# Inverse square roots on GpSimd by a power, in place of a chain of small operations on VectorE

## The chip, the cores and the metric

The kernel runs on all eight cores of one Trainium2 chip, the same program on each core over its own stretch of tokens. The metric is the device time of the slowest core in microseconds; the time of a kernel is the median of its runs.

## What is computed

One block of single-head attention over 2048 tokens of 128 channels (softmax over the whole score matrix), and on its result a transformer of six layers, each a windowed attention with 16 heads of 64 channels and a gated feed-forward. What the change touches are the two normalisations in such a layer, cut from the reference:

```python
def l2norm(t):
    return t / jnp.maximum(jnp.linalg.norm(t, axis=-1, keepdims=True), 1e-12)
...
q = l2norm(q) * qs          # each query and key of each head
k = l2norm(k) * ksc
q = q * cos * scale + rotate_half(q) * sin * scale
k = k * cos * inv + rotate_half(k) * sin * inv
out = local_attention(q, k, v)
...
mu = x.mean(-1, keepdims=True)
var = ((x - mu) ** 2).mean(-1, keepdims=True)
xn = (x - mu) / jnp.sqrt(var + 1e-05) * g + bln
hg = xn @ W1 + b1
a, gate = jnp.split(hg, 2, -1)
return a * jax.nn.gelu(gate, approximate=False) @ W2 + b2
```

## The kernel before, in words

Each core keeps 512 tokens in four tiles of 128 and recomputes what its neighbours would have to send. Layer by layer fewer tiles are needed: `TILES` lists the pairs (layer, tile), `E` = 20 in all. The first part (up to some 130 us) is the attention block, with the folding of Wv and Wo beside it. The rest is a software pipeline over the 20 tiles, written out by hand: every engine has its own loop over rounds `n`, and in a round it works on up to four tiles of different age: projections, rotary and norms of tile n, scores, softmax and values of tile n-1, output projection and feed-forward of tile n-2, the last residual of tile n-3. The order of the calls in each loop is the order of the instructions on that engine; the engines meet only in semaphores. `need(engine, name, e)` waits until the semaphore of step `name` has counted tile e. Attention steps come in two halves of 8 heads (h = 0, 1).

In a round VectorE (DVE) does in this order: masks and maxima of the scores (`masked_scores` L1099, `score_maxima` L1108), rotary products of the queries (`rotary_queries` L1040, L1041), sums of squares per head (`query_norms` L1058, `key_norms` L1065), softmax sums (`inverse_sums` L1115, L1116), rotary products of the keys (`rotary_keys` L1050, L1051), the residual (L1123), mean and variance of the feed-forward input (`ffn_statistics` L1133, L1134). Then comes `inverse_norms(n, n - 2)`: 32 sums of squares (16 heads, queries and keys) and one variance stand side by side in the 33 columns of `nw_x`; L1073 adds the layer norm's epsilon, L1079 takes the maximum with 1e-24, and `rsqrt` (L905 to L912) makes all 33 inverse square roots from an integer guess and two refinements, eight dependent operations, each followed by a wait of the engine on itself (`link`). With L1079 that is a chain of nine. The result goes into one of two buffers `rk` and releases three things: `ffn_normalised` (L1141, VectorE, tile n-2), `normed_keys` (L1091, VectorE, tile n) and `normed_queries` (L1256, GpSimd, tile n). VectorE goes on with `rotary_keys(n, 0)`, then `hidden_gated` (L1152), which needs the feed-forward matmuls.

What waits behind them: TensorE (PE) stands after the products of the probabilities with the values (L579) at `normed_by_channel` (a transposition at L365 of what L1141 wrote), then `keys_by_channel(n, 1)` (L365, of what L1091 wrote), `gate` and `up` (L615), the transpositions of the queries, `down` (L635), and the scores of the tile (L558). ScalarE (ACT) copies out of PSUM in its own order: after `probs_kept` (L817) and a table load it does `values_kept(n - 1, 1)` (L823), then `ffn_normed` (L839), on which L615 waits.

GpSimd (POOL) has seven kinds of instruction in the loop, all elementwise over 128x512 or 128x256: sums of the two rotary products (`queries_rotated` L1243, `keys_rotated` L1249), multiplication of the queries by their inverse norms (L1256), subtraction of the score maxima (`scores_below_max` L1263, which the exponential L811 of ScalarE waits for), multiplication of the probabilities by the inverse sums (`probabilities` L1270), the rotary tables (L1235).

Of the kernel before, what the change touches and what calls it, by code (L numbers as in the profile page):

```python
# [17 lines left out]
ALU = mybir.AluOpType  # L18
ACT = mybir.ActivationFunctionType
AX = mybir.AxisListType  # L20
# [84 lines left out]
def program(nc, x, xo, wq, bq, wk, bk, wv, bv, wqkv, wvt, qs, ks, wo, lng, lnb, w1, b1, w2, b2, c, wmod,  # L105
# [3 lines left out]
    with ctx:  # L109
        def sb(name, *shape, dt=F32):  # L110
            return ctx.enter_context(nc.sbuf_tensor(name, [P, *shape], dt))

        def sem(name):
            return ctx.enter_context(nc.semaphore(name))
# [14 lines left out]
        x1 = sb("x1", OWN)  # L129
        QTz = [sb("QTz%d" % i, 2 * 1024) for i in range(1)]  # L130
        KT = [sb("KT%d" % i, PR * (P + W)) for i in range(1)]
        small = sb("small", 1024)
        arena = sb("arena", 190 * P)
        at = [0]

        def cols(n):
            at[0] += n
            return small[:, at[0] - n:at[0]]
# [12 lines left out]
        rinv, carry, flag = cols(16), cols(1), cols(1)  # L151
        st2, mv2 = cols(6), cols(2)
        rk = [cols(33), cols(33)]
        smax, rsum = cols(16), cols(16)
        dummy = {ACT.Exp: cols(2), ACT.Gelu: cols(2)}

# [68 lines left out]
        def KTh(e, h):  # L225
# [19 lines left out]
                                                            sem("a_gs"), sem("v_z"), sem("t_z"), sem("v_vs"))  # L245
        t_av, v_x1, t_x1t, v_xn2, t_x2T, a_xa = (sem("t_av"), sem("v_x1"), sem("t_x1t"), sem("v_xn2"),
                                                 sem("t_x2T"), sem("a_xa"))
        g_init, v_edge = sem("g_init"), sem("v_edge")
        v_fin, t_fin, a_fin = sem("v_fin"), sem("t_fin"), sem("a_fin")

        names = "t_xw t_x2 t_xn t_hg t_ha t_w2 a_xs a_xw a_xs2 a_xnT a_gel v_xb v_rs v_lnx v_h v_xa g_tab".split()
        halved = ("t_pq t_pk t_sc t_trk t_trq t_pT t_y t_out a_sqq a_sqk a_ex a_kcar a_KT a_QT a_pT a_y "
                  "v_qq v_ssq v_ms v_mx v_kk v_ssk v_ri v_kn g_qr g_kr g_sub g_qn g_pn").split()
        S = {n: sem("p" + n) for n in names + [n + h for n in halved for h in "01"]}
# [636 lines left out]
        def _(dve):  # L891
# [162 lines left out]
            def query_norms(e, h):  # L1054
                if live(e):
                    need(dve, "a_sqq%d" % h, e)
                    need(dve, "v_rs", e - 1)
                    V.tensor_reduce(nw_x[:, 8 * h:8 * h + 8], groups(half_of(sqq, 0, h)), AX.X, ALU.add)\  # L1058
                        .then_inc(S["v_ssq%d" % h], 1)

            def key_norms(e, h):
                if live(e):
                    need(dve, "a_sqk%d" % h, e)
                    need(dve, "v_rs", e - 1)
                    V.tensor_reduce(nw_x[:, 16 + 8 * h:24 + 8 * h], groups(half_of(sqk, 0, h)), AX.X, ALU.add)\  # L1065
                        .then_inc(S["v_ssk%d" % h], 1)

            def inverse_norms(a, c_):

                if not (live(a) or live(c_)):  # L1070
                    return
                if live(c_):
                    V.tensor_scalar(nw_x[:, 32:33], mv2[:, 1:2], LN_EPS, None, ALU.add)  # L1073
                else:
                    V.memset(nw_x[:, 32:33], 1.0)
                if live(a):
                    for name in ("v_ssq0", "v_ssq1", "v_ssk0", "v_ssk1"):
                        need(dve, name, a)
                    link(V.tensor_scalar(nw_x[:, 0:32], nw_x[:, 0:32], NORM_EPS2, None, ALU.max))  # L1079
                else:  # L1080
                    link(V.memset(nw_x[:, 0:32], 1.0))
                need(dve, "g_qn0", a - 2)
                need(dve, "g_qn1", a - 2)
                rsqrt(33, nw_x[:, 0:33], rk[a % 2]).then_inc(S["v_rs"], 1)

            def normed_keys(e, h):
                if live(e):
                    need(dve, "v_rs", e)
# [41 lines left out]
            def ffn_statistics(e):  # L1130
                if live(e):
                    need(dve, "t_x2", e)
                    link(V.bn_stats(st2, x2p))  # L1133
                    link(V.bn_aggr(mv2, st2))  # L1134

            def ffn_normalised(e):

                if live(e):
                    dve.wait_ge(S["v_rs"], e + 3)
                    need(dve, "t_xn", e - 1)  # L1140
                    V.tensor_scalar(xn2, x2p, mv2[:, 0:1], rk[e % 2][:, 32:33], ALU.subtract, ALU.mult)\  # L1141
                        .then_inc(S["v_lnx"], 1)
# [43 lines left out]
            for n in range(0, E + 3):  # L1186
                ffn_residual(n - 3)
                result(n - 4)
                masked_scores(n - 1, 1)
                score_maxima(n - 1, 1)  # L1190
                if n > 0:
                    rotary_queries(n, 0)
                if n > 0:
                    rotary_queries(n, 1)
                masked_scores(n - 1, 0)
                query_norms(n, 0)
                score_maxima(n - 1, 0)
                inverse_sums(n - 1, 1)
                rotary_keys(n, 1)
                inverse_sums(n - 1, 0)  # L1200
                attention_residual(n - 2)
                key_norms(n, 1)
                query_norms(n, 1)
                ffn_statistics(n - 2)
                key_norms(n, 0)
                inverse_norms(n, n - 2)
                ffn_normalised(n - 2)
                normed_keys(n, 1)
                rotary_keys(n, 0)
                hidden_gated(n - 2)  # L1210
                normed_keys(n, 0)
            result(E - 1)
# [2 lines left out]
        def _(pool):  # L1215
# [5 lines left out]
                G.memset(q_[:, :], 0.0)  # L1221
            for k_ in KT:
                G.memset(k_[:, :], 0.0)
            G.memset(xa[:, 0:PAD], 0.0)
            G.memset(xb[:, :], 0.0).then_inc(g_init, 1)

            def groups(ap):
                return ap.rearrange("p (h k) -> p h k", h=H // 2)

            def scaled_tables(e):  # L1230
                if live(e):
# [18 lines left out]

            def normed_queries(e, h):
                if live(e):
                    need(pool, "v_rs", e)
# [18 lines left out]

            pool.wait_ge(t_x2T, 1)
            pool.wait_ge(s_tab, 32)
            for n in range(-2, E + 0):
                queries_rotated(n, 0)
                normed_queries(n, 1)
                normed_queries(n, 0)
                keys_rotated(n, 0)
                scaled_tables(n + 2)  # L1280
                scores_below_max(n, 1)
                scores_below_max(n, 0)
                probabilities(n, 1)
                probabilities(n, 0)
                keys_rotated(n + 1, 1)
                queries_rotated(n + 1, 1)


_INS = ["L0_attn_x", "L0_attn_Wq", "L0_attn_bq", "L0_attn_Wk", "L0_attn_bk", "L0_attn_Wv", "L0_attn_bv",
# [41 lines left out]
```

## Time and profile before

| | |
|---|---|
| time, median of 3 runs | 619.53 us (619.52 to 619.63) |
| profiled execution, its own time | 616.11 us |
| span of its slowest core (core 1) | 614.3 us (all cores 610.2 to 614.3) |
| TensorE, VectorE busy | 497.2 us (81%), 454.5 us (74%) |
| ScalarE, GpSimd busy | 384.9 us (63%), 254.3 us (41%) |
| mean granted TensorE clock | 0.903 |

How to read it: busy shares are means over the first part and the pipeline. Where two engines of a hand-written pipeline take turns, none is near 100%, and the round is as long as the longest cycle of waits through all of them. Line numbers are those of the kernel before; the functions of the change have other numbers.

### The profile page before, as it was taken

To read this page: it belongs to the slowest core of one execution; us is meant where nothing else is said; L and a number is where in the kernel's file an instruction comes from. 1 tells how busy PE (TensorE), PEld (TensorE's weight loads), DVE (VectorE), ACT (ScalarE), POOL (GpSimd) and SP (SyncE) were. 2 spreads that over 40 slices of the span, in tenths; PEclk is the share of its full clock that TensorE was granted. 3 is DMA by queue.
4 is the path that set the end of the run, shared out by engine and by line. 5 is a ranking of instruction groups with operands and counts; after the bars stand their busy time and mean duration, and the time that the engine had idled before them with its cause. 6 is when DMAs were issued, how large, how long until landed. Compare 5 with 4: busy or idle time off the path is not lost.

```text
span 614.3 us, 11028 instructions; the slowest of 8 cores (610.2 to 614.3 us)
## 1 busy us (share of the span) xinstructions
PE 497.2 (81%) x3662; PEld 373.0 (61%) x3662; DVE 454.5 (74%) x1048; ACT 384.9 (63%) x730; POOL 254.3 (41%) x231
## 2 busy tenths in 40 slices
PE   3899999565977977977977977978979879779674
PEld 3466654233766766765755765865766667567563
DVE  5565663778877879769879779769778789788633
ACT  1647763245765866767766667767758668658641
POOL 5000000067437446356456355455465375364320
PEclk9999999668888978879989889879779799889896
DMA  6925633000002000102000120003000100000000
GB/s 180 207 74 102 144 96 105 0 0 1 11 2 68 2 2 1 45 2 69 2 1 1 42 71 2 2 25 88 2 0 3 35 1 2 2 0 2 1 1 13
DMA packets 22242, 21.56 MB, mean 35 GB/s; under 512 B 7470, under 2 KB 19372, under 8 KB 21292
## 3 DMA queue, kind: packets, MB, share of 16 engines
q1 hardware_dynamic: 21756, 20.41, 13.2%
q10 hardware_dynamic: 432, 0.46, 0.3%
q8 instruction: 30, 0.49, 0.3%
q14 instruction: 24, 0.20, 0.1%
HBM read 20.67 MB, written 0.20 MB: 34 GB/s over the span
## 4 chain that ended last, share of the span: by engine, by line
PE 41%; DVE 41%; issue 13%; ACT 2%; DMA 1%; POOL 1%; DVEq 1%; SPq 0%; ACTq 0%; POOLq 0%
PE ps L365 9%; PE ps L615 7%; PE ps L456 5%; PE ps L508 4%; DVE small L1065 4%; DVE arena L1091 4%; DVE small L1115 4%; PE ps L558 4%; DVE small L905 4%; DVE arena L1041 4%; PE ps L440 3%; DVE small L1079 3%; PE ps L635 2%; DVE small L1058 2%; DVE small L1108 2%
## 5 line engine op out<-in xcount | busy, mean ns | idle before, releaser
L365 PE MATMUL ps<-ident,arena 128*128 128x128 f32 x588 | 110.0, 328 | 88.5 <-DVE arena L1141 51.4
L365 PEld LDWEIGHTS ps<-ident,arena 128*128 128x128 f32 x588 | 82.3, 167 | 122.2 <-DVE arena L1141 59.2
L1263 POOL TENSOR_TENSOR arena<-arena,small 128x512 f32<-128x512 f32 x40 | 41.8, 1045 | 162.3 <-DVE small L1108 162.3
L508 PE MATMUL ps<-wqk,arena 128*128 128x512 f32 x160 | 89.6, 647 | 6.5 <-issue 3.8
L594 PEld LDWEIGHTS ps<-arena,wvo 128*128 128x128 f32 x640 | 74.4, 192 | 8.7 <-issue 8.6
L594 PE MATMUL ps<-arena,wvo 128*128 128x128 f32 x640 | 74.8, 275 | 0.0
L1256 POOL TENSOR_TENSOR arena<-arena,small 128x512 f32<-128x512 f32 x40 | 50.0, 1270 | 34.4 <-DVE small L912 34.4
L804 ACT ACTIVATE QTz<-ps 64x512 f32<-64x512 f32 x80 | 47.3, 592 | 20.8 <-PE ps L365 19.9
L1249 POOL TENSOR_TENSOR arena<-arena 128x512 f32<-128x512 f32 x40 | 50.8, 1269 | 15.9 <-DVE arena L1051 15.9
L1235 POOL TENSOR_TENSOR arena<-tabb,scl 128x256 f32<-128x256 f32 x20 | 14.6, 734 | 102.9 <-PE ps L365 102.9
L558 PEld LDWEIGHTS ps<-KT,QTz 128*64 128x64 f32 x1280 | 42.0, 140 | 21.1 <-issue 17.2
L1152 DVE SCALAR_TENSOR_TENSOR arena<-ps,b1c,arena 128x128 f32<-128x128 f32 (+1 forms) x60 | 17.3, 344 | 46.6 <-PE ps L615 43.6
L615 PE MATMUL ps<-arena,w1b 128*128 128x128 f32 (+1 forms) x240 | 49.9, 389 | 1.4 <-ACT arena L839 1.4
L1243 POOL TENSOR_TENSOR arena<-arena 128x512 f32<-128x512 f32 x40 | 49.7, 1265 | 0.0
L558 PE MATMUL ps<-KT,QTz 128*64 128x64 f32 x1280 | 47.0, 227 | 2.6 <-issue 1.6
L1270 POOL TENSOR_TENSOR arena<-arena,small 128x512 f32<-128x512 f32 x40 | 41.8, 1045 | 17.3 <-DVE small L1116 17.3
L615 PEld LDWEIGHTS ps<-arena,w1b 128*128 128x128 f32 (+1 forms) x240 | 46.5, 281 | 1.8 <-issue 1.8
L579 PE MATMUL ps<-arena 64*128 64x256 f32 x320 | 40.0, 387 | 6.1 <-ACT arena L817 6.1
L1091 DVE TENSOR_TENSOR arena<-arena,small 128x512 f32<-128x512 f32 x40 | 39.4, 985 | 4.1 <-POOL arena L1249 4.1
L508 PEld LDWEIGHTS ps<-wqk,arena 128*128 128x128 f32 x160 | 25.5, 198 | 26.9 <-issue 23.9
L793 ACT ACTIVATE KT<-ps 128x512 f32<-128x512 f32 x40 | 23.9, 597 | 27.5 <-PE ps L365 25.7
L823 ACT ACTIVATE arena<-ps 128x1024 f32<-128x1024 f32 x40 | 40.8, 1020 | 0.5
(126 smaller groups left out, 961.2 us busy)
## 6 DMA issues: line engine op xcount, KB each, us to landing
wqk<-in_L_ffn_Wqkv SPq DMA_DIRECT2D x6, 1024.0 KB, 6.5
arena<-values_by_channel SPq DMA_DIRECT2D x4, 512.0 KB, 6.2
arena<-in_L_ffn_Wo SPq DMA_DIRECT2D x8, 256.0 KB, 7.4
w1b<-in_L_ffn_W SPq DMA_DIRECT2D x6, 341.0 KB, 3.3
arena<-const_own_mask SPq DMA_DIRECT2D x1, 1216.0 KB, 14.5
arena<-in_L_attn_x SPq DMA_DIRECT2D x4, 256.0 KB, 7.1
tabb<-values_by_channel SPq DMA_DIRECT2D x2, 512.0 KB, 8.3
wqk<-in_L_ffn_Wo SPq DMA_DIRECT2D x4, 256.0 KB, 9.3
```

Source lines behind the costliest of these rows:

```text
L365: return nc.tensor.transpose(o, i, ident[0:n, 0:n])
L508: return mm(o, xs[e % 2][:, W:], wqk[:, w:w + 512], start=True, stop=True)
L558: last = mm(sc[h][64 * (w % 2):64 * (w % 2) + 64, o:o + 64], Qz[:, p, w, :], K3[:, p, W * w:W * w + NK], start=True, stop=True)
L594: last = mm(op.rearrange("p (w q) -> p w q", w=4), wvo[:, o:o + P], y4[:, :, j // 2, j % 2, :], start=(h == 0 and j == 0), stop=(h == 1 an ...
L615: last = mm(o[0:kn, P * j:P * j + P], w1b[:, w:w + kn], xnT, start=True, stop=True)
L804: last = A(Qz[DH * r:DH * r + DH, :, :, r, :], q4[DH * r:DH * r + DH], ACT.Copy)
L1091: V.tensor_tensor(k_, k_, rk[e % 2][:, 16 + 8 * h:24 + 8 * h][:, :, None] .broadcast_to([P, H // 2, DH]), ALU.mult).then_inc(S["v_kn%d" % ...
L1243: G.tensor_tensor(q_, q_, half_of(qsn, 0, h), ALU.add).then_inc(S["g_qr%d" % h], 1)
L1249: G.tensor_tensor(k_, k_, half_of(ksn, 0, h), ALU.add).then_inc(S["g_kr%d" % h], 1)
L1256: G.tensor_tensor(q_, q_, rk[e % 2][:, 8 * h:8 * h + 8][:, :, None].broadcast_to([P, H // 2, DH]), ALU.mult).then_inc(S["g_qn%d" % h], 1)
L1263: G.tensor_tensor(s_, s_, smax[:, 8 * h:8 * h + 8][:, :, None].broadcast_to([P, H // 2, NK]), ALU.subtract).then_inc(S["g_sub%d" % h], 1)
L1270: G.tensor_tensor(p_, p_, rinv[:, 8 * h:8 * h + 8][:, :, None].broadcast_to([P, H // 2, NK]), ALU.mult).then_inc(S["g_pn%d" % h], 1)
```

## The change

The maximum and the inverse square root of the 33 columns move to GpSimd: a `tensor_scalar` maximum and a `tensor_tensor` power with a column block of -0.5. The sums of squares are written into a new buffer `gw_x` for it; the addition of the layer norm's epsilon moves into `ffn_statistics`; the semaphore `v_rs` of VectorE becomes `g_rs` of GpSimd. On VectorE `rotary_keys(n, 0)` goes ahead of `ffn_normalised` and `normed_keys(n, 1)`. The loop of GpSimd is written in another order. The first part of the kernel still uses `rsqrt` on VectorE.

```diff
             def query_norms(e, h):
...
-                    need(dve, "v_rs", e - 1)
-                    V.tensor_reduce(nw_x[:, 8 * h:8 * h + 8], groups(half_of(sqq, 0, h)), AX.X, ALU.add)\
+                    need(dve, "g_rs", e - 1)
+                    V.tensor_reduce(gw_x[:, 8 * h:8 * h + 8], groups(half_of(sqq, 0, h)), AX.X, ALU.add)\
...
-            def inverse_norms(a, c_):
...
-                if live(c_):
-                    V.tensor_scalar(nw_x[:, 32:33], mv2[:, 1:2], LN_EPS, None, ALU.add)
...
-                    link(V.tensor_scalar(nw_x[:, 0:32], nw_x[:, 0:32], NORM_EPS2, None, ALU.max))
...
-                rsqrt(33, nw_x[:, 0:33], rk[a % 2]).then_inc(S["v_rs"], 1)
...
             def ffn_statistics(e):
...
                     link(V.bn_aggr(mv2, st2))
+                    dve.wait_ge(S["g_rs"], e + 2)
+                    V.tensor_scalar(gw_x[:, 32:33], mv2[:, 1:2], LN_EPS, None, ALU.add).then_inc(S["v_st"], 1)
...
             def ffn_normalised(e):
...
-                    dve.wait_ge(S["v_rs"], e + 3)
+                    dve.wait_ge(S["g_rs"], e + 3)
...
                 key_norms(n, 0)
-                inverse_norms(n, n - 2)
+                rotary_keys(n, 0)
                 ffn_normalised(n - 2)
                 normed_keys(n, 1)
-                rotary_keys(n, 0)
                 hidden_gated(n - 2)
                 normed_keys(n, 0)
...
+            def inverse_norms(a, c_):
+
+                if not (live(a) or live(c_)):
+                    return
+                if live(a):
+                    for name in ("v_ssq0", "v_ssq1", "v_ssk0", "v_ssk1"):
+                        need(pool, name, a)
+                if live(c_):
+                    need(pool, "v_st", c_)
+                G.tensor_scalar(gw_y, gw_x, NORM_EPS2, None, ALU.max).then_inc(g_ch, 1)
+                chained[0] += 1
+                pool.wait_ge(g_ch, chained[0])
...
+                G.tensor_tensor(rk[a % 2], gw_y, minus_half, ALU.pow).then_inc(S["g_rs"], 1)
...
-            for n in range(-2, E + 0):
+            scaled_tables(0)
+            scaled_tables(1)
+            for n in range(0, E + 2):
+                scores_below_max(n - 1, 1)
+                queries_rotated(n, 1)
                 queries_rotated(n, 0)
+                scores_below_max(n - 1, 0)
+                probabilities(n - 1, 1)
+                probabilities(n - 1, 0)
+                keys_rotated(n, 1)
+                inverse_norms(n, n - 2)
                 normed_queries(n, 1)
                 normed_queries(n, 0)
                 keys_rotated(n, 0)
                 scaled_tables(n + 2)
-                scores_below_max(n, 1)
-                scores_below_max(n, 0)
-                probabilities(n, 1)
-                probabilities(n, 0)
-                keys_rotated(n + 1, 1)
-                queries_rotated(n + 1, 1)
```

Where it moves instructions. First GpSimd, a round of the steady loop, from `scores_below_max` of a half (L1263 before, L1270 in the change) to the tables. Before:

```order
33 L1263 TENSOR_TENSOR arena<-arena,small 128x512 x2
34 L1270 TENSOR_TENSOR arena<-arena,small 128x512 x2
35 L1249 TENSOR_TENSOR arena<-arena 128x512
36 L1243 TENSOR_TENSOR arena<-arena 128x512 x2
37 L1256 TENSOR_TENSOR arena<-arena,small 128x512 x2
38 L1249 TENSOR_TENSOR arena<-arena 128x512
39 L1235 TENSOR_TENSOR arena<-tabb,scl 128x256
```

and in the change:

```order
33 L1270 TENSOR_TENSOR arena<-arena,small 128x512
34 L1250 TENSOR_TENSOR arena<-arena 128x512 x2
35 L1270 TENSOR_TENSOR arena<-arena,small 128x512
36 L1277 TENSOR_TENSOR arena<-arena,small 128x512 x2
37 L1256 TENSOR_TENSOR arena<-arena 128x512
38 L1227 TENSOR_SCALAR small<-small 128x33
39 L1235 TENSOR_TENSOR small<-small 128x33
40 L1263 TENSOR_TENSOR arena<-arena,small 128x512 x2
41 L1256 TENSOR_TENSOR arena<-arena 128x512
42 L1242 TENSOR_TENSOR arena<-tabb,scl 128x256
```

The two sums of the queries' rotary products (L1243, now L1250) stand between the two halves of the subtraction of maxima; the maximum (L1227) and the power (L1235) stand behind the first half of the keys' rotary sums and ahead of the multiplication of the queries (L1256, now L1263).

Then VectorE, the same round, from the statistics of the feed-forward input to `hidden_gated`. Before:

```order
370 L1134 BN_AGGR small<-small 128x2
371 L1065 TENSOR_REDUCE small<-arena 128x8
372 L1073 TENSOR_SCALAR small<-small 128x1
373 L1079 TENSOR_SCALAR small<-small 128x32
374 L905 TENSOR_SCALAR small<-small 128x33
375 L906 TENSOR_TENSOR small<-small 128x33
376 L907 SCALAR_TENSOR_TENSOR small<-small 128x33
377 L908 SCALAR_TENSOR_TENSOR small<-small 128x33
```

and in the change:

```order
312 L1117 BN_AGGR small<-small 128x2
313 L1119 TENSOR_SCALAR small<-small 128x1
314 L1066 TENSOR_REDUCE small<-arena 128x8
315 L1051 TENSOR_TENSOR arena<-ps,arena 128x512
316 L1052 TENSOR_TENSOR arena<-ps,arena 128x512
317 L1126 TENSOR_SCALAR arena<-ps,small 128x128
318 L1074 TENSOR_TENSOR arena<-arena,small 128x512
319 L1137 SCALAR_TENSOR_TENSOR arena<-ps,b1c,arena 128x128 x2
```

Behind the last sum of squares (L1065, now L1066) the chain of nine is gone, and the two rotary products of the keys' other half (L1050 and L1051, now L1051 and L1052) stand in its place, ahead of `ffn_normalised` (L1141, now L1126) and of `normed_keys` (L1091, now L1074).

## Rows read from the trace of the kernel before

**Rows 1.** The page, part 4: shares of the chain that ended last, by engine
```profile
PE 41%; DVE 41%; issue 13%; ACT 2%; DMA 1%; POOL 1%; DVEq 1%; SPq 0%; ACTq 0%; POOLq 0%
```

**Rows 2.** Who waited for whom, 140 to 600 us: us in total, times, longest
```profile
PE ps L365 <- DVE arena L1141: 48.3, 19, 2.8
```

**Rows 3.** VectorE in order of time, one round: start us, length us, line, idle before
```profile
300.36 0.68 DVE L1041 TENSOR_TENSOR arena<-ps,arena 128x512 f32<-128x512 f32 x1
...
303.63 0.69 DVE L1050 TENSOR_TENSOR arena<-ps,arena 128x512 f32<-128x512 f32 x1
...
304.84 0.68 DVE L1115 TENSOR_REDUCE small<-arena 128x8 f32<-128x512 f32 x1
...
307.57 0.69 DVE L1065 TENSOR_REDUCE small<-arena 128x8 f32<-128x512 f32 x1
308.17 0.14 DVE L1073 TENSOR_SCALAR small<-small 128x1 f32<-128x1 f32 x1
308.46 0.91 DVE L1079 TENSOR_SCALAR small<-small 128x32 f32<-128x32 f32 x1
309.41 1.18 DVE L905 TENSOR_SCALAR small<-small 128x33 int32<-128x33 int32 x1
...
312.22 0.41 DVE L1141 TENSOR_SCALAR arena<-ps,small 128x128 f32<-128x128 f32 x1
```

**Rows 4.** VectorE in order of time, the last tile but one, GpSimd idle
```profile
588.26 0.15 DVE L1073 TENSOR_SCALAR small<-small 128x1 f32<-128x1 f32 x1
...
588.49 0.18 DVE L905 TENSOR_SCALAR small<-small 128x33 int32<-128x33 int32 x1
...
590.30 0.41 DVE L1141 TENSOR_SCALAR arena<-ps,small 128x128 f32<-128x128 f32 x1
```

**Rows 5.** GpSimd: two groups of the page's part 5, two rows in order of time
```profile
L1249 POOL TENSOR_TENSOR arena<-arena 128x512 f32<-128x512 f32 x40 | 50.8, 1269 | 15.9 <-DVE arena L1051 15.9
L1235 POOL TENSOR_TENSOR arena<-tabb,scl 128x256 f32<-128x256 f32 x20 | 14.6, 734 | 102.9 <-PE ps L365 102.9
...
302.91 1.05 POOL L1263 TENSOR_TENSOR arena<-arena,small 128x512 f32<-128x512 f32 x1 [3.29 <-DVE small L1108]
...
308.06 2.49 POOL L1243 TENSOR_TENSOR arena<-arena 128x512 f32<-128x512 f32 x2
```

**Rows 6.** ScalarE in order of time, the same round
```profile
303.99 0.63 ACT L811 ACTIVATE arena<-arena 128x512 f32<-128x512 f32 x1 [0.54 <-POOL arena L1263]
...
307.11 1.15 ACT L817 ACTIVATE arena<-ps 128x512 f32<-128x512 f32 x2
...
309.95 1.02 ACT L823 ACTIVATE arena<-ps 128x1024 f32<-128x1024 f32 x1
```

**Rows 7.** VectorE in order of time, further starts of L1141, one in each round
```profile
170.85 0.41 DVE L1141 TENSOR_SCALAR arena<-ps,small 128x128 f32<-128x128 f32 x1
...
290.01 0.41 DVE L1141 TENSOR_SCALAR arena<-ps,small 128x128 f32<-128x128 f32 x1
...
405.72 0.41 DVE L1141 TENSOR_SCALAR arena<-ps,small 128x128 f32<-128x128 f32 x1
429.71 0.41 DVE L1141 TENSOR_SCALAR arena<-ps,small 128x128 f32<-128x128 f32 x1
...
570.84 0.41 DVE L1141 TENSOR_SCALAR arena<-ps,small 128x128 f32<-128x128 f32 x1
```

**Rows 8.** TensorE in order of time
```profile
290.48 0.33 PE L365 MATMUL ps<-ident,arena 128*128 128x128 f32 x1 [2.35 <-DVE arena L1141]
...
307.95 2.00 PE L579 MATMUL ps<-arena 64*128 64x256 f32 x16 [0.33 <-ACT arena L817]
...
406.18 0.48 PE L365 MATMUL ps<-ident,arena 128*128 128x128 f32 x1 [2.74 <-DVE arena L1141]
```

**Rows 9.** Windows: length, busy of PE, PEld, DVE, ACT, POOL, granted clock, DMA, GB/s
```profile
287.00:310.00 23.00, 18.74 (x178) 14.40 (x174) 20.11 (x43) 17.44 (x35) 13.06 (x13) 1.00 0.09 31
...
411.00:412.00 1.00, 1.00 (x7) 1.00 (x6) 0.88 (x4) 0.03 (x1) 0.00 (x0) 0.50 0.00 0
```

More of the change, by code:

```diff
@@ L131, in program @@
         KT = [sb("KT%d" % i, PR * (P + W)) for i in range(1)]
-        small = sb("small", 1024)
+        small = sb("small", 1152)
         arena = sb("arena", 190 * P)
@@ L153, in program @@
         rk = [cols(33), cols(33)]
+        gw_x, gw_y, minus_half = cols(33), cols(33), cols(33)
         smax, rsum = cols(16), cols(16)
@@ L247, in program @@
                                                  sem("t_x2T"), sem("a_xa"))
-        g_init, v_edge = sem("g_init"), sem("v_edge")
+        g_ch, g_init, v_edge = sem("g_ch"), sem("g_init"), sem("v_edge")
         v_fin, t_fin, a_fin = sem("v_fin"), sem("t_fin"), sem("a_fin")
-        names = "t_xw t_x2 t_xn t_hg t_ha t_w2 a_xs a_xw a_xs2 a_xnT a_gel v_xb v_rs v_lnx v_h v_xa g_tab".split()
+        names = "t_xw t_x2 t_xn t_hg t_ha t_w2 a_xs a_xw a_xs2 a_xnT a_gel v_xb v_st g_rs v_lnx v_h v_xa g_tab".split()
         halved = ("t_pq t_pk t_sc t_trk t_trq t_pT t_y t_out a_sqq a_sqk a_ex a_kcar a_KT a_QT a_pT a_y "
@@ L1063, in key_norms @@
                     need(dve, "a_sqk%d" % h, e)
-                    need(dve, "v_rs", e - 1)
-                    V.tensor_reduce(nw_x[:, 16 + 8 * h:24 + 8 * h], groups(half_of(sqk, 0, h)), AX.X, ALU.add)\
+                    need(dve, "g_rs", e - 1)
+                    V.tensor_reduce(gw_x[:, 16 + 8 * h:24 + 8 * h], groups(half_of(sqk, 0, h)), AX.X, ALU.add)\
                         .then_inc(S["v_ssk%d" % h], 1)
-            def inverse_norms(a, c_):
-                if not (live(a) or live(c_)):
-                    return
-                if live(c_):
-                    V.tensor_scalar(nw_x[:, 32:33], mv2[:, 1:2], LN_EPS, None, ALU.add)
[L1074 to L1078, printed above, removed]
-                    link(V.tensor_scalar(nw_x[:, 0:32], nw_x[:, 0:32], NORM_EPS2, None, ALU.max))
[L1080 to L1083, printed above, removed]
-                rsqrt(33, nw_x[:, 0:33], rk[a % 2]).then_inc(S["v_rs"], 1)
             def normed_keys(e, h):
                 if live(e):
-                    need(dve, "v_rs", e)
+                    need(dve, "g_rs", e)
                     need(dve, "g_kr%d" % h, e)
@@ L1223, in _ @@
                 G.memset(k_[:, :], 0.0)
+            G.memset(minus_half, -0.5)
+            G.memset(gw_x[:, 0:33], 1.0)
             G.memset(xa[:, 0:PAD], 0.0)
@@ L1228, in groups @@
                 return ap.rearrange("p (h k) -> p h k", h=H // 2)
+            chained = [0]
+            def inverse_norms(a, c_):
[9 more added lines that the diff above has]
+                pool.wait_ge(g_ch, chained[0])
+                need(pool, "v_kn0", a - 2)
+                need(pool, "v_kn1", a - 2)
+                need(pool, "v_lnx", a - 4)
+                need(pool, "g_qn0", a - 2)
+                need(pool, "g_qn1", a - 2)
+                G.tensor_tensor(rk[a % 2], gw_y, minus_half, ALU.pow).then_inc(S["g_rs"], 1)
             def scaled_tables(e):
@@ L1252, in normed_queries @@
                 if live(e):
-                    need(pool, "v_rs", e)
+                    need(pool, "g_rs", e)
                     need(pool, "g_qr%d" % h, e)
```

## The prediction

> **What bounds the kernel now.** I read the chain of waits first: TensorE and VectorE hold 41% each, GpSimd 1% [rows 1]. So neither is full, they take turns, and the reader should look for the place where they hand over. The list of waits names it: TensorE stands 48.3 us in 19 waits on L1141, the layer-normed input of the feed-forward [rows 2]. Then I read one round in order of time. The last sum of squares (L1065) starts at 307.57, the chain of inverse square roots follows, and L1141 starts at 312.22 [rows 3]: 4.05 us from the start of L1073 to L1141, in which VectorE is busy but nobody else gets anything. The round is the distance between two starts of L1141. There are 18 starts from 170.85 to 570.84, so 17 rounds of 23.53 us on average [rows 7].
>
> Two things lie in that number. The first is that the chain is longer than its arithmetic. Near the end, where GpSimd is idle, L1073 to L1141 takes 2.04 us (588.26 to 590.30), with L905 at 0.18 us; in the round it is 4.05 us, with L905 at 1.18 and L1079 at 0.91 [rows 3, 4]. GpSimd is in L1243 from 308.06 to 310.55 then [rows 5]. So 2.0 us of the 4.05 are VectorE standing behind GpSimd's instructions. The second is the clock. The round 290.01 to 312.22 ran at full clock (1.00, 2.4 GHz) and took 22.21 us; that from 405.72 to 429.71 had a stretch at 0.50 (1.2 GHz) and took 23.99 us [rows 3, 7, 9]. The stretch at half clock begins behind the wait of TensorE for L1141, which was 2.74 us long there and 2.35 us at 290.48 [rows 8]. Full clock in all rounds would be worth 23.53 - 22.21 = 1.32 us a round.
>
> **The change, part by part,** on the round that ended with L1141 at 312.22.
>
> *GpSimd's new order.* The two sums of the queries' rotary products now stand ahead of the subtraction for the second half. They can start when L1041 ends, 300.36 + 0.68 = 301.04 [rows 3], and take 2.49 us as a pair [rows 5], so with 0.05 us to react the subtraction starts at 303.58 and not at 302.91 [rows 5]: 0.67 late. The exponential (L811) started at 303.99 and takes 0.63 [rows 6]; it now ends at 305.29. L1115, which reads it, started at 304.84 without a wait [rows 3]; it is 0.45 late, and all behind it on VectorE too. That is a cost of the change. In return GpSimd is free for the inverse norms: its multiplications and the keys' sum are done by about 308.6, since the 2.49 us that stood there are gone.
>
> *VectorE.* The addition of epsilon (0.14 us [rows 3]) now stands ahead of the last sum of squares: 0.12 later. So that sum ends at 307.57 + 0.68 + 0.45 + 0.12 = 308.8. Then come the two rotary products, 1.21 us as a pair (303.63 to 304.84 [rows 3]): VectorE reaches L1141 at 310.0 at the earliest. They were hidden behind a wait for the matmuls of L615 before, and that wait simply grows by them.
>
> *The maximum and the power on GpSimd.* No row shows either. The groups at 512 and 256 columns take 1269 and 734 ns [rows 5], which is 2.09 ns a column and 0.20 us fixed; for 33 columns an ordinary operation is 0.27 us. So the maximum runs from 308.9 to 309.2, and the power starts at 309.3. Call its length X; L1141 can start at 309.35 + X. Lower end: X = 0.27, if a power costs what any operation costs. Upper end: VectorE's unhindered chain of 2.04 us [rows 4] done twice, once for a logarithm and once for an exponential, 4.1 us. My value: 18 inner steps (twice VectorE's nine) over 33 columns at 2.09 ns, 1.24, and 0.20 fixed: X = 1.4 us. It is nearer the lower end, since rows 5 show that a column costs GpSimd little once an instruction runs. L1141 then starts at 310.75, 1.47 us earlier than now.
>
> *What is late next.* ScalarE must normalise (L839) before L615 can run, and L839 stands behind L823. L823 ran 309.95 to 310.97 [rows 6] and moves by the same 0.45, to 311.42. L1141 needs 0.8 us to reach L839 (290.01 to the transposition's end at 290.81 [rows 7, 8]). So an L1141 earlier than 310.6 buys nothing: the gain is capped at 1.6 us a round, whatever X is below 1.25. TensorE's values end at 309.95 [rows 8], now 310.4, so its wait shrinks from 2.7 to about 0.8 us. With no wait of over 2 us left I expect full clock in every round.
>
> *Unchanged.* L1091 still meets GpSimd's multiplications of the queries, which start with it as before. The last two tiles have no chain behind a busy GpSimd: 2.04 us there against some 0.15 + 0.3 + X + 0.2 on GpSimd, no difference. One more wait is added for L1119 on the round before, long satisfied.
>
> **Sum.** 20 rounds have the chain beside a busy GpSimd; at 1.4 us (the first two have somewhat less than 1.47) that is 28 us. The clock gives 17 times 1.32, 22 us. Against the profiled execution's own 616.1 us: 566 us. The median of the runs is 3.4 us above that execution, so 569 us.
>
> **Rivals.**
> *A, the slower side: the power costs more than the chain it replaces.* It decides at X = 312.22 - 309.35 = 2.87 us: above it L1141 is later than now. At the upper end, X = 4.1, L1141 starts at 313.45, 1.23 us late, in 20 rounds 25 us, and with TensorE's wait over 3 us each round has its stretch at half clock (23.99 against 23.53, 8 us): 619.5 + 33 = 652 us. For it: a power is no basic operation, and no row prices one. Against it: 33 columns are few, and the chain it replaces costs 4.05 us, not 2.04. The same operation shape is slower there: 1.27 us for L1249 against 0.68 for VectorE's reductions over as many columns [rows 3, 5]. The Trainium skill's "GPSIMD Engine Reference" (Performance versus the Vector engine) calls GpSimd the wrong choice for ordinary elementwise work and gives 1.96 times VectorE's time for an addition of two tensors; by that rule, an estimate from its figure, the unhindered chain would become 4.0 us and this rival would be right.
>
> *B: the clock does not hold.* Waits of 0.8 to 1 us remain at the same place, and the stretch at half clock comes anyway. Then only the 28 us are gained: 591 us. For it: the stretch began after 2.74 us but not after 2.35 [rows 8], so the border is thin and other things than one wait may set it. A power of 2 to 2.5 us lands here too (585 to 605 us).
>
> *C: the cap by ScalarE is not there* (L823 moves forward with a shorter round). Then a short power lets L1141 start at 310.0 and L1091 find GpSimd half done: 2.2 + 0.35 us in 20 rounds, 51 us, with the clock 73: 546 us.
>
> *D: nothing changes:* X lies at 2.9 us, or VectorE's long waits behind GpSimd only move from the chain to L1091 and L1141. The Trainium skill's "SBUF — State Buffer" (Who interferes with whom) says that a VectorE instruction with two SBUF inputs is blocked by a GpSimd instruction that reads SBUF. By that rule L1091 would pay if GpSimd began the queries earlier than it, but it starts them on the same semaphore, so at most 0.6 us moves. 615 to 623 us.
>
> **How the numbers follow.** Forecast (560 to 580 us) 0.42; B and middle values of X, 0.22; C, 0.07; D, 0.05; A, 0.24, of which 0.08 lies below X = 3.3 and 635 us. The range 548 to 635 holds all but 0.16 above and a little below. About 0.2% (1.2 us) is what a measurement of this kernel can tell from no change. Faster 0.72, the same 0.04, slower 0.24.
>
> **What would show it.** Right: the power's row on GpSimd at 1 to 2 us; TensorE's wait for the layer-normed input under 1 us a round; the round near 20.8 us; a granted clock of 1.00 from 170 us on; VectorE some 3.6 us a round less busy; ScalarE's L839 no longer waiting for TensorE. The 0.45 us must show as a new wait of the second softmax sum (now L1098) for ScalarE's exponential. Wrong: a power above 2.9 us (rival A), or a clock below 0.95 in the rounds with short waits (rival B). If the round shrinks by less than 1 us with a short power, some other cycle of waits bounds it, and the time stays above 595 us.

## The result, and the profile after

The changed kernel takes 703.08 us (median of 4 runs, 702.41 to 703.79) against 619.52 us before, measured beside it: 1.136 times the time, 95% interval 1.133 to 1.138. The forecast was 569 us with a range of 548 to 635. It was wrong in direction and in size. The chip has a second, slower state that some executions fall into; the ratios and their intervals leave those executions out, the medians do not.

The profiled execution took 703.79 us, the span of its slowest core 702.0 us (614.3 before). The page's parts 1 and 5 of the kernel after, the three lines that changed most:

```profile
PE 526.8 (75%) x3662; PEld 399.9 (57%) x3662; DVE 387.2 (55%) x848; ACT 385.7 (55%) x730; POOL 385.4 (55%) x277
...
L1235 POOL TENSOR_TENSOR small<-small 128x33 f32<-128x33 f32 x22 | 125.1, 5684 | 1.8
...
L1126 DVE TENSOR_SCALAR arena<-ps,small 128x128 f32<-128x128 f32 x20 | 8.2, 410 | 105.3 <-POOL small L1235 105.3
```

VectorE has lost 67 us of work and GpSimd gained 131, 125.1 of them in the 22 powers of 5.68 us. L1126 is the old L1141; VectorE now stands idle 105.3 us ahead of it, and all of that ends with the power.

The list of waits of the kernel after (us in total, times, longest) answers to [rows 2]:

```profile
DVE arena L1126 <- POOL small L1235: 105.3, 20, 6.2
PE ps L366 <- DVE arena L1126: 105.1, 20, 7.4
```

TensorE's wait for the layer-normed input has more than doubled, from 48.3 us in 19 waits (51.4 in 20 over the whole execution) to 105.1 us in 20. One round of GpSimd and of VectorE in order of time (start us, length us; in brackets the idle time before and what ended it):

```profile
302.89 2.51 POOL L1250 TENSOR_TENSOR arena<-arena 128x512 f32<-128x512 f32 x2 [1.75 <-DVE arena L1042]
305.35 1.05 POOL L1270 TENSOR_TENSOR arena<-arena,small 128x512 f32<-128x512 f32 x1
...
311.46 0.30 POOL L1227 TENSOR_SCALAR small<-small 128x33 f32<-128x33 f32 x1 [1.08 <-DVE small L1066]
311.84 5.68 POOL L1235 TENSOR_TENSOR small<-small 128x33 f32<-128x33 f32 x1
317.60 2.49 POOL L1263 TENSOR_TENSOR arena<-arena,small 128x512 f32<-128x512 f32 x2
```

```profile
310.53 0.69 DVE L1066 TENSOR_REDUCE small<-arena 128x8 f32<-128x512 f32 x1
311.13 0.68 DVE L1051 TENSOR_TENSOR arena<-ps,arena 128x512 f32<-128x512 f32 x1
311.73 0.68 DVE L1052 TENSOR_TENSOR arena<-ps,arena 128x512 f32<-128x512 f32 x1
317.56 0.41 DVE L1126 TENSOR_SCALAR arena<-ps,small 128x128 f32<-128x128 f32 x1 [5.14 <-POOL small L1235]
...
335.51 0.69 DVE L1098 TENSOR_REDUCE small<-arena 128x8 f32<-128x512 f32 x1 [0.41 <-ACT arena L812]
```

VectorE is ready for L1126 at 312.41 and gets it at 317.56. The round, again from L1126 to L1126, can be read from the first and the last start of 18 (17 rounds), to set beside [rows 7]:

```profile
179.80 0.41 DVE L1126 TENSOR_SCALAR arena<-ps,small 128x128 f32<-128x128 f32 x1 [5.49 <-POOL small L1235]
...
645.71 0.41 DVE L1126 TENSOR_SCALAR arena<-ps,small 128x128 f32<-128x128 f32 x1 [5.15 <-POOL small L1235]
...
690.59 0.41 DVE L1126 TENSOR_SCALAR arena<-ps,small 128x128 f32<-128x128 f32 x1 [6.17 <-POOL small L1235]
```

27.41 us a round against 23.53, in 17 rounds 65.9 us. The first start, behind the first three powers, is 9.0 us later than before (179.80 against 170.85), and from the last full round's L1126 to the last tile's it is 44.9 us (32.4 before: 570.84 to 603.25), 12.5 us more. The end behind it adds 0.4. Together 87.7 us, the difference of the two spans.

The clock is the second thing to see. TensorE in order of time, and four windows of 1 us (columns as in [rows 9]):

```profile
318.02 0.47 PE L366 MATMUL ps<-ident,arena 128*128 128x128 f32 x1 [4.92 <-DVE arena L1126]
```

```profile
315.00:316.00 1.00, 0.00 (x0) 0.00 (x0) 0.00 (x0) 0.00 (x0) 1.00 (x1) 0.54 0.00 0
...
324.00:325.00 1.00, 1.00 (x6) 1.00 (x6) 0.41 (x1) 0.99 (x2) 0.00 (x0) 0.50 0.00 0
...
328.00:329.00 1.00, 1.00 (x3) 0.37 (x2) 0.68 (x2) 0.88 (x3) 0.49 (x1) 0.81 0.00 0
...
330.00:331.00 1.00, 1.00 (x31) 0.93 (x28) 1.00 (x3) 0.92 (x2) 0.00 (x0) 1.00 0.08 16
```

The clock falls to 0.50 (1.2 GHz) while TensorE waits, before 316 us, and stays there through the feed-forward matmuls until past 325. In the kernel before, the stretch of the round from 405.72 reached from shortly before the end of the wait (406.18 [rows 8]) to between 412 and 413:

```profile
405.00:406.00 1.00, 0.00 (x0) 0.00 (x0) 0.86 (x4) 0.00 (x0) 0.24 (x1) 0.94 0.00 0
...
412.00:413.00 1.00, 1.00 (x8) 1.00 (x7) 0.58 (x1) 0.99 (x2) 0.00 (x0) 0.64 0.69 125
```

Read in windows of 0.25 us, 16 of the 18 waits of the kernel before (core 1, 171 to 571 us) have a stretch at 0.50 with them, 3.0 to 6.8 us long and begun from 0.5 us before to 2.4 us behind the wait's end, and two have none; in the changed kernel each of the 18 has one, of 6.5 to 10.0 us. One thing more slows this core: its clock stands at 0.81 between the stretches until about 330 us, as in the third window. Core 0, which shows next to none of that, has rounds of 27.17 us (L1126 at 178.25 and 640.11), so some 0.24 us of a round's 27.41 go with the 0.81.

### The profile page after: what moved, and what is told of

It is laid out like the page before. It is cut to its first block and busy times, and to the rows that moved or that the text cites. A ratio compares the mean times of both kernels' runs of the same rounds, so it can differ in the third digit from the quotient of the medians.

```text
span 702.0 us, 10932 instructions; the slowest of 8 cores (696.1 to 702.0 us)
## 1 busy us (share of the span) xinstructions
PE 526.8 (75%) x3662; PEld 399.9 (57%) x3662; DVE 387.2 (55%) x848; ACT 385.7 (55%) x730; POOL 385.4 (55%) x277
## 5 line engine op out<-in xcount | busy, mean ns | idle before, releaser
L366 PE MATMUL ps<-ident,arena 128*128 128x128 f32 x588 | 120.0, 348 | 152.7 <-DVE arena L1126 105.1
L366 PEld LDWEIGHTS ps<-ident,arena 128*128 128x128 f32 x588 | 88.7, 177 | 189.6 <-DVE arena L1126 113.4
L1235 POOL TENSOR_TENSOR small<-small 128x33 f32<-128x33 f32 x22 | 125.1, 5684 | 1.8
L1270 POOL TENSOR_TENSOR arena<-arena,small 128x512 f32<-128x512 f32 x40 | 41.7, 1043 | 117.8 <-DVE small L1091 117.8
L595 PEld LDWEIGHTS ps<-arena,wvo 128*128 128x128 f32 x640 | 79.7, 203 | 9.3 <-issue 9.2
L595 PE MATMUL ps<-arena,wvo 128*128 128x128 f32 x640 | 79.9, 287 | 0.0
L1250 POOL TENSOR_TENSOR arena<-arena 128x512 f32<-128x512 f32 x40 | 50.1, 1274 | 35.1 <-DVE arena L1042 35.1
L1126 DVE TENSOR_SCALAR arena<-ps,small 128x128 f32<-128x128 f32 x20 | 8.2, 410 | 105.3 <-POOL small L1235 105.3
L840 ACT ACTIVATE arena<-ps,small 128x128 f32<-128x128 f32 x20 | 9.2, 459 | 96.9 <-PE ps L366 96.9
L616 PE MATMUL ps<-arena,w1b 128*128 128x128 f32 (+1 forms) x240 | 55.0, 418 | 1.3 <-ACT arena L840 1.3
L616 PEld LDWEIGHTS ps<-arena,w1b 128*128 128x128 f32 (+1 forms) x240 | 51.9, 309 | 1.8 <-issue 1.8
L1256 POOL TENSOR_TENSOR arena<-arena 128x512 f32<-128x512 f32 x40 | 50.6, 1266 | 1.2 <-DVE arena L1052 1.2
L1263 POOL TENSOR_TENSOR arena<-arena,small 128x512 f32<-128x512 f32 x40 | 50.0, 1270 | 1.6
L1074 DVE TENSOR_TENSOR arena<-arena,small 128x512 f32<-128x512 f32 x40 | 39.4, 984 | 17.1 <-POOL small L1235 10.7
L580 PE MATMUL ps<-arena 64*128 64x256 f32 x320 | 43.5, 414 | 4.3 <-ACT arena L818 3.9
```

What stands on the lines that cost most here:

```text
L366: return nc.tensor.transpose(o, i, ident[0:n, 0:n])
L580: last = mm(yp[h][:, o:o + 256].rearrange("p (a m) -> p a m", a=PR // 2), xw[e % 2][rows, P * par:P * par + P], half_of(pT, e, h)[rows, :] ...
L595: last = mm(op.rearrange("p (w q) -> p w q", w=4), wvo[:, o:o + P], y4[:, :, j // 2, j % 2, :], start=(h == 0 and j == 0), stop=(h == 1 an ...
L616: last = mm(o[0:kn, P * j:P * j + P], w1b[:, w:w + kn], xnT, start=True, stop=True)
L1235: G.tensor_tensor(rk[a % 2], gw_y, minus_half, ALU.pow).then_inc(S["g_rs"], 1)
L1250: G.tensor_tensor(q_, q_, half_of(qsn, 0, h), ALU.add).then_inc(S["g_qr%d" % h], 1)
```

## The experiments

Two theories stood after the result. The first: the power's length on the path is the whole loss, and the rest of the change gains what it was priced at. The second: the new order of the instructions has a part in it. The prediction's own sum with X = 5.68 us gives L1141 at 315.03, 2.81 us late in 20 rounds, with 8 us of clock 684 us for the median; 19 us were unexplained.

**The change without its power (e1_standin).** A multiplication of two columns of constants stands in for the power (`tenth` is 0.1), so the norms are a constant and the kernel does not compute the function.

```diff
-G.tensor_tensor(rk[a % 2], gw_y, minus_half, ALU.pow).then_inc(S["g_rs"], 1)
+G.tensor_tensor(rk[a % 2], tenth, minus_half, ALU.mult).then_inc(S["g_rs"], 1)
```

> The changed kernel with the power replaced by a product of two constant columns blocks of the same size (33 columns), so that inverse norms and variance are a constant; everything else as changed. Theory 1 (the whole loss is the power's length on the path; the rest of the change gains what was predicted for it): the operation takes 0.27 us, the round falls to about 20.7 us, the granted clock is near 1.00, the time 565 us, 555 to 578. Theory 2 (the new order on GpSimd and VectorE costs too, or another cycle of waits bounds the round, which would also explain the 19 us by which the changed kernel is slower than the sum with a power of 5.68 us gives, 684): 590 us or more.

It took 547.07 us, 0.888 of the kernel before (0.881 to 0.894). So the reordering costs nothing net, it gains, and more than I had priced: the time is below the 555 to 578 us expected. One window over its steady part shows the clock at 1.00 throughout, and a round of it follows:

```profile
180.00:500.00 320.00, 283.29 (x2670) 219.99 (x2669) 251.22 (x509) 260.39 (x497) 205.24 (x210) 1.00 0.08 22
```

```profile
306.10 0.40 DVE L1127 TENSOR_SCALAR arena<-ps,small 128x128 f32<-128x128 f32 x1
306.42 1.10 DVE L1075 TENSOR_TENSOR arena<-arena,small 128x512 f32<-128x512 f32 x1
```

```profile
306.33 1.02 ACT L825 ACTIVATE arena<-ps 128x1024 f32<-128x1024 f32 x1
307.24 0.46 ACT L841 ACTIVATE arena<-ps,small 128x128 f32<-128x128 f32 x1
```

```profile
307.57 0.66 PE L367 MATMUL ps<-ident,arena 128*128 128x128 f32 x4 [0.68 <-DVE arena L1075]
308.07 1.49 PE L617 MATMUL ps<-arena,w1b 128*128 128x128 f32 x12
```

L1127 (the old L1141) starts right behind the rotary products, with no wait. ScalarE's layer norm (L841) does run directly behind L825, as I had feared, and ends at 307.70. But TensorE first transposes the normed keys, which it gets from VectorE only at 307.5, and its matmuls (L617) start at 308.07. ScalarE has 0.4 us to spare there. The cap at 310.6 in the prediction was not on the path. The round is 19.93 us (L1127 at 166.51 and 505.39).

**The power in two pieces (e2_split).**

```diff
-G.tensor_tensor(rk[a % 2], gw_y, minus_half, ALU.pow).then_inc(S["g_rs"], 1)
+G.tensor_tensor(rk[a % 2][:, 0:32], gw_y[:, 0:32], minus_half[:, 0:32], ALU.pow)
+G.tensor_tensor(rk[a % 2][:, 32:33], gw_y[:, 32:33], minus_half[:, 32:33], ALU.pow).then_inc(S["g_rs"], 1)
```

> The changed kernel with the power in two instructions, 32 columns and 1 column. If a power costs a time for each column, (5.68 - 0.20) / 33 = 0.166 us, the first takes 5.5 us and the second 0.37 us, and the time rises by some 4 us to 707. If it is a fixed start-up, both take about 5 us and the time rises by 100 us.

The trace's views of the two lines (count, shortest, middle and longest in ns):

```profile
L1235 POOL TENSOR_TENSOR small<-small x22: 5449/5452/5455, 125.9 to 686.6; 128x32 f32<-128x32 f32 x22
...
L1236 POOL TENSOR_TENSOR small<-small x22: 547/553/553, 131.4 to 692.1; 128x1 f32<-128x1 f32 x22
```

31 columns are 4899 ns: 158 ns a column and 0.39 us fixed. An addition costs 2.09 ns a column [rows 5], so a power is some 76 additions. The time of the single run was 705.67 us, where 707 was expected. It is a price for each column, no start-up.

**Six and sixteen columns (e6_pow6, e7_pow16).** The stand-in for the first 27 or 17 columns, a real power for the rest:

```diff
-G.tensor_tensor(rk[a % 2], tenth, minus_half, ALU.mult).then_inc(S["g_rs"], 1)
+G.tensor_tensor(rk[a % 2][:, 0:27], tenth[:, 0:27], minus_half[:, 0:27], ALU.mult)
+G.tensor_tensor(rk[a % 2][:, 27:33], gw_y[:, 27:33], minus_half[:, 27:33], ALU.pow).then_inc(S["g_rs"], 1)
```

> As e1_standin (norms of 27 columns a constant), but the last 6 of the 33 columns by a real power, so that the result comes a set time later. By e2_split a power is 0.395 us and 0.158 us a column, so 6 columns take 1.34 us, near the 1.4 us of the prediction. Theory 1 (the round pays for what of the power reaches past VectorE's rotary products, and the clock holds as long as TensorE's wait is short): L1127 1.1 us later in 20 rounds, normed_keys 0.2 us longer, the last two tiles 1.3 us each: 547 + 22 + 4 + 3 = 576 us, 568 to 584, granted clock above 0.95. Rival (any lengthening brings the stretch at half clock back): 590 us or more.

> As e6_pow6 with 16 of 33 columns by a real power: 0.395 + 16 x 0.158 = 2.92 us, the length at which the prediction put the point of no gain (2.87). Theory 1: L1127 2.7 us later in 20 rounds (54), normed_keys 4, the last two tiles 6: 611 us with the clock held; with a stretch at half clock in each round again, some 20 us more, 631. The clock is expected to fall, since TensorE waits 2.7 us or more: 625, 611 to 635. Rival (threshold wrong, the rest of the change gains more than priced): below 605 us.

The powers took 1.35 and 2.92 us, as the price by columns says. The multiplication ahead of them adds to the delay, as two rows of e7_pow16 show:

```profile
317.87 0.22 POOL L1237 TENSOR_TENSOR small<-small 128x17 f32<-128x17 f32 x1
318.05 2.92 POOL L1238 TENSOR_TENSOR small<-small 128x16 f32<-128x16 f32 x1
```

The result comes 3.10 us after the start of L1237; with six columns it is 1.54 us, in e1_standin 0.25. With six columns the profiled execution took 576.5 us, inside the expectation; the median of all, 584.98 us, is just outside it, and the ratio to the kernel before is 0.938 (0.931 to 0.944). Its round was 21.35 us. With sixteen columns it was 636.52 us, 1.029 (1.026 to 1.033), just above what I gave it, and the round 24.27 us (171.26 to 583.86). So the point of no gain lies below a delay of 3.10 us. By length alone its round would be 19.93 + 3.10 - 0.25 = 22.8 us (an estimate), 0.6 above the 22.21 of the kernel before at full clock and below that kernel's mean of 23.53. The other 1.5 us of the 24.27 go with the clock: the mean granted clock was 0.86 to 0.92 by core. Part of that is again a clock of 0.81, until about 300 us on this core; the eleven rounds behind it average 23.9 us.

**The clock by itself (e10_fill).** The changed kernel with its full power, but TensorE does not stand idle in front of it:

```diff
+def filler(e):
+    if live(e):
...
+        for _ in range(40):
+            tr(xnp, ident[:, :])
...
                 values(n - 1, 0)
+                filler(n - 2)
                 normed_by_channel(n - 2)
```

> The changed kernel, and TensorE does 40 transpositions of the unit matrix, whose result is overwritten by the next real one, in each round just ahead of normed_by_channel, where it waits some 5 us for the power's result; at full clock they take about 4.5 us. They compute nothing that is used. Theory (of the 83 us some 30 come from the clock: each round of the changed kernel has a stretch at half clock that begins in TensorE's wait): the granted clock is near 1.00 in the rounds, a round falls from 27.4 to about 25.4 us, the time from 703 to 669 us, 662 to 680. Rival (the power's length alone sets the round, the clock follows from it and costs nothing): within 4 us of 703.

664.38 us, 1.077 of the kernel before (1.075 to 1.080), against 1.136 for the changed kernel. That is 39 us by the two medians; the kernel before, measured beside each, was 3 us faster this time, so by the ratios it is 36. A window over 100 us and the place of the filling:

```profile
320.00:420.00 100.00, 88.13 (x823) 71.65 (x822) 62.55 (x125) 64.45 (x124) 72.08 (x52) 1.00 0.06 18
```

```profile
303.44 4.56 PE L366 MATMUL ps<-ident 128*128 128x128 f32 x40 [0.24 <-ACT arena L792]
308.51 0.33 PE L366 MATMUL ps<-ident,arena 128*128 128x128 f32 x1 [0.51 <-DVE arena L1135]
```

The clock is 1.00, the round 25.33 us (180.64 to 611.23), 2.08 less than 27.41. Nothing else changed: the power is as long, and the transpositions compute nothing. 17 x 2.08 = 35 us lie in the full rounds. Some of it may be the 0.81 clock of the changed kernel's slowest core, which this run does not show in its rounds; against core 0 with its 27.17 us the difference is 1.84 us a round.

At full clock the power can now be priced by itself. The round is 25.33 us with it and 19.93 us with the stand-in, 5.40 us more for an operation that is 5.43 us longer (5.68 against 0.25). What its result is late, the round is longer.

**The power off the path (e5_offpath).** The stand-in, and a real power into spare columns at the end of GpSimd's round:

```diff
+            def spare_power(e):
+                if live(e):
+                    G.tensor_tensor(spare, tenth, minus_half, ALU.pow)
...
                 keys_rotated(n, 0)
                 scaled_tables(n + 2)
+                spare_power(n)
```

> As e1_standin, with a real power of 33 columns added in each of the 20 rounds at the end of GpSimd's round, behind the rotary tables, where nobody waits for its result. Theory 1 (only the wait for the power's result costs, not GpSimd's occupation): within 4 us of e1_standin. Rival (GpSimd's occupation or its port costs): the power fills 5.7 us where GpSimd has about 3.7 us idle, the subtraction of maxima behind it is late by 2 us, up to 40 us above e1_standin.

548.43 us, 0.887 (0.885 to 0.890), against 547.07 us. GpSimd in order of time:

```profile
289.75 5.68 POOL L1241 TENSOR_TENSOR small<-small 128x33 f32<-128x33 f32 x1
295.40 1.05 POOL L1276 TENSOR_TENSOR arena<-arena,small 128x512 f32<-128x512 f32 x1
296.53 2.51 POOL L1256 TENSOR_TENSOR arena<-arena 128x512 f32<-128x512 f32 x2
```

The same 5.68 us, 20 times, cost next to nothing: a round is 19.94 us against 19.93, and the medians are 1.4 us apart. GpSimd's occupation at this place is free; the wait for the result is what was paid. The operands were one constant here, and the length is that of real norms.

**VectorE's order undone (e9_rotback).**

```diff
-                rotary_keys(n, 0)
                 ffn_normalised(n - 2)
                 normed_keys(n, 1)
+                rotary_keys(n, 0)
```

> The changed kernel with VectorE's order as before: rotary_keys(n, 0) behind ffn_normalised and normed_keys(n, 1). Theory 1 (the round is set by the power; VectorE idles 5.1 us before L1126 and 3.8 us before the gated product, either hides the two products): within 3 us of the changed kernel, 700 to 706 us. Rival (the order of VectorE has a part in the loss): 690 us or less.

702.29 us, 1.136 (1.133 to 1.139): no difference, as expected. VectorE's idle time before L1126 grew to 6.34 us in that round and that before the gated product shrank.

**GpSimd's order alone (e4_chain).** The kernel before, chain of nine and all, with the change's order on GpSimd:

```diff
-            for n in range(-2, E + 0):
+            scaled_tables(0)
+            scaled_tables(1)
+            for n in range(0, E + 2):
+                scores_below_max(n - 1, 1)
+                queries_rotated(n, 1)
                 queries_rotated(n, 0)
+                scores_below_max(n - 1, 0)
+                probabilities(n - 1, 1)
+                probabilities(n - 1, 0)
+                keys_rotated(n, 1)
                 normed_queries(n, 1)
                 normed_queries(n, 0)
...
```

> The kernel before with VectorE untouched and only GpSimd's loop in the order of the change (the sums of the queries' rotary products ahead of the second subtraction of maxima), without maximum and power on GpSimd. Theory 1: GpSimd is idle while VectorE's chain runs, so the distance from L1073 to L1141 falls from 4.05 to about 2.1 us; the second softmax sum waits 0.45 us for the exponential; L1141 is 1.5 us earlier, the clock holds, the time is 569 us, 560 to 590. Theory 2 (the new order costs more than it gives): at or above 619 us; if the chain shortens but something else bounds the round: 600 to 615 us.

574.99 us, 0.930 (0.927 to 0.933), inside the expectation: faster than both kernels. VectorE and GpSimd of it in order of time:

```profile
310.22 0.69 DVE L1115 TENSOR_REDUCE small<-arena 128x8 f32<-128x512 f32 x1 [0.41 <-ACT arena L811]
...
313.56 0.14 DVE L1073 TENSOR_SCALAR small<-small 128x1 f32<-128x1 f32 x1
313.85 0.18 DVE L1079 TENSOR_SCALAR small<-small 128x32 f32<-128x32 f32 x1
314.07 0.18 DVE L905 TENSOR_SCALAR small<-small 128x33 int32<-128x33 int32 x1
...
315.88 0.41 DVE L1141 TENSOR_SCALAR arena<-ps,small 128x128 f32<-128x128 f32 x1
```

```profile
312.23 1.27 POOL L1249 TENSOR_TENSOR arena<-arena 128x512 f32<-128x512 f32 x1
315.92 1.04 POOL L1256 TENSOR_TENSOR arena<-arena,small 128x512 f32<-128x512 f32 x1 [2.43 <-DVE small L912]
```

The chain takes 2.32 us from L1073 to L1141, not 4.05; L1079 is 0.18 us and not 0.91, L905 0.18 and not 1.18 [rows 3]. The instructions are the same ones. GpSimd had ended its work at 313.50 and stands idle until the chain's result releases it. The Trainium skill's "SBUF — State Buffer" (Who interferes with whom) says that a VectorE `tensor_scalar` can enter a mode in which it and a GpSimd instruction exclude each other, the later one standing until the other has finished. The trace agrees: in the round of [rows 3] the two took 1.73 us longer than here, and L905 ended at 310.59, where GpSimd's pair L1243 ended at 310.55 [rows 3, 5]. On the mean of all rounds it is 1.5 us (773 and 1135 ns against 196 and 181).

The round fell from 23.53 to 21.45 us. The shortest rounds, at full clock, are 20.93 against 22.21 us: 1.28 less, about the 1.73 less the 0.41 that the second softmax sum waits. The rest is clock. It did not hold in every round, though: 5 of 17 have a stretch at 0.50 of some 3 us, behind waits of TensorE of only 1.0 to 1.4 us.

**A better order (e8_order2), and with filling (e11_fill8).**

```diff
                 queries_rotated(n, 1)
-                queries_rotated(n, 0)
                 scores_below_max(n - 1, 0)
+                queries_rotated(n, 0)
                 probabilities(n - 1, 1)
```

> As e4_chain (chain on VectorE), but on GpSimd only the sum for half 1 stands ahead of the second subtraction of maxima, the sum for half 0 behind it. The subtraction is then on time and the wait of 0.41 us of the second softmax sum for the exponential goes in 20 rounds: 575 - 8 = 567 us, 563 to 571. Rival (the probabilities of half 1, now 1.2 us later, come late for TensorE's transpositions): no gain, 573 us or more.

> As e8_order2, with 8 such transpositions of the unit matrix, 0.9 us, in TensorE's wait of 1 to 1.5 us. The rounds of e8_order2 at full clock take 20.5 us, the mean over 17 is 20.97: if the filling keeps the clock, up to 8 us are gained, 557 to 562; if the clock's stretches have another cause, no gain, or a few us more where the filling reaches past the wait: 564 to 570.

e8_order2 took 565.10 us, 0.914 (0.912 to 0.917), 2 us better than expected. The second softmax sum (L1115 at 304.68) has no wait any more. With eight transpositions in TensorE's wait it was 561.15 us, 0.911 (0.908 to 0.913). The intervals overlap, so the filling's gain is likely and not settled. e8_order2 beats both kernels and computes everything.

## Why the prediction was wrong, step by step

**The power's length: the step that failed.** I took X = 1.4 us from "18 inner steps over 33 columns at 2.09 ns", with an upper end of 4.1 us from doubling VectorE's chain. It is 5.68 us, beyond both. Neither derivation was a bound: one assumed how many steps a power has, the other that GpSimd's software would go through it at VectorE's speed. My reason for the low value, that a column costs GpSimd little once an instruction runs, came from an addition; a column of a power costs 76 times as much. Rows of other operations gave me a lower end and nothing above it. I should have let the upper end open, and given rival A more than 0.24. That the wait for the power's result is what the round pays was right: 5.40 us of round for 5.43 us of power (e10_fill, e1_standin).

**Its decision point** was placed at 2.87 us. With a delay of 3.10 us (e7_pow16) the kernel is 2.9% slower, with 1.54 us (e6_pow6) it is faster; between them nothing was measured. A straight line through 576.5 us (the profiled execution of e6_pow6) and 636.5 us meets the 618 us of the kernel before at some 2.6 us, an estimate. So the point was placed a little too high. The rule of the Trainium skill that I set against the change ("GPSIMD Engine Reference", Performance versus the Vector engine) came out on the right side, with 4.0 us where 5.68 was measured; I had argued it away with the 4.05 us of the hindered chain, which e4_chain shows could be had down to 2.32 without any power. My row beside it compared GpSimd's sum with VectorE's reductions, another operation. For the same one, a multiplication of 128x512, the kernel before has 1.27 us on GpSimd (L1256) and 0.68 us on VectorE where nothing hinders it:

```profile
175.93 0.68 DVE L1091 TENSOR_TENSOR arena<-arena,small 128x512 f32<-128x512 f32 x1
```

That is 1.9 times, near the 1.96 that the Trainium skill gives there for an addition. A power keeps to no such factor.

**The clock: right as a gain, mis-sized as a loss.** I gave 1.32 us a round if the clock held; in e1_standin it did, at 1.00. For the slower side I added 0.46 us a round (8 us). The changed kernel pays 2.08 us a round by e10_fill, 0.76 more than the 1.32 before, 13 us in 17 rounds, of which up to 4 are the 0.81 clock of its slowest core. The stretch at half clock was not a step that is there or not: it was 3.0 to 6.8 us long before and 6.5 to 10.0 in the changed kernel. Nor does it hang on a wait of over 2 us, as I took it to: e4_chain has it in 5 of 17 rounds behind waits of 1.0 to 1.4 us, so rival B's doubt about short waits was right in part.

**The last two tiles: wrong with the power.** "No difference" hung on X = 1.4. There the unhindered chain was 2.04 us; maximum and power with their gaps are 6.1, 4.1 us more, and twice that is 8. 12.5 us were lost from the last full round on; in e10_fill, with TensorE kept busy, it is 6.9 us (39.3 us for the tail, 32.4 before), so some 5.6 us of the loss go with the clock, an estimate.

**The sum again with what was measured.** Rounds at full clock 25.33 - 22.21 = 3.12 us longer, 17 times: 53 us. Clock 13. The start, 9. The last tiles 12.5, the end 0.4. That is the 87.7 us between the spans. The prediction's 2.81 us a round for X = 5.68 is near the 3.12. So the 19 us that its sum lacks with the right X are mostly the last two tiles (12.5, none in the sum), then 5 us of clock and 5 us of rounds at full clock; against them stand 4 us, since the changed kernel's median is not above its profiled execution, as it is for the kernel before.

**VectorE stands behind GpSimd: right.** The 2.0 us that I read from rows 3 and 4 appear as 1.73 in e4_chain. My 2.04 us for the unhindered chain was short by 0.28: the last tiles have a fill of 0.09 us (L1081) where the rounds have the maximum L1079, and with that the chain is 2.32.

**The cost of GpSimd's new order: right.** 0.45 us late was forecast; the second softmax sum waits 0.41 us, in the changed kernel, in e1_standin and in e4_chain, and e8_order2 removes it. The slack of VectorE was right as well: the two rotary products are hidden either way (e9_rotback).

**ScalarE's cap: wrong.** I took ScalarE's place in the queue for the path, with a cap of 1.6 us a round; e1_standin gained 22.21 - 19.93 = 2.28 us at full clock. TensorE's own order puts the transposed keys ahead of those matmuls, and they come later. Rival C, which had the round without the cap, gave 546 us; e1_standin took 547.07.

**The frame held.** With six columns of power, X near my 1.4 (1.54 us to the result), the profiled execution took 576.5 us against my 566 for one; the excess is a round of 21.35 us and not 20.75.

## What to carry to other kernels

An operation that no row of the trace shows has no upper bound from its neighbours; a single instruction of it, timed at two widths, would have settled this change before it was built. Where an engine's chain looks long, compare its instructions with the same ones at a place where the other engines are idle: here the chain fell from 4.05 to 2.32 us by moving another engine's work, with no new operation. And a wait that lengthens a round can be paid twice, once as a wait and once as TensorE's clock in the work behind it.

## What was not expected of the hardware

- An elementwise power on GpSimd in fp32 takes 0.39 us and 158 ns for each column of 128 partitions: 0.55, 1.35, 2.92, 5.45 and 5.68 us for 1, 6, 16, 32 and 33 columns, the same for the norms and for one constant.
- TensorE can buy its clock with useless work. Forty transpositions of the unit matrix a round, 91 us of extra matmul time in all, made the changed kernel 36 to 39 us faster.
- The longer wait of TensorE (5 us against 2.7) went with longer stretches at half clock, 6.5 to 10.0 us against 3.0 to 6.8 and in two rounds none; but waits of 1.0 to 1.4 us had them too, in 5 of 17 rounds of e4_chain. What sets their length was not tried.
- Two small VectorE operations of 0.18 us took 0.91 and 1.18 us beside GpSimd's sums over 128x512.
